# A third staging slot, an earlier end of the weight pieces, and more products behind the mixing steps

## The chip, the cores and the metric

The kernel runs on the 8 cores of one Trainium2 chip, and each core computes one of the 8 batch rows by itself. The time is the device time of the slowest core, in microseconds (us). Three executions of the kernel before took 280.32, 280.87 and 282.65 us; the median is 280.87 us.

## The reference: four stages on one row of 100 tokens

Per core there are 100 tokens of width 512 (`x`) and 1444 context vectors of width 512. All is float32. Each stage adds its output, times a gate, to `x`:

```
x = x + tanh(g_xattn[0]) * attention_with_16_heads(layernorm(x), context)
x = x + tanh(g_ffn[0])   * stream_mixing(layernorm(x))
x = x + tanh(g_xattn[1]) * single_head_attention(layernorm(x), context)
x = x + tanh(g_ffn[1])   * gated_feed_forward(layernorm(x))       # width 1376
```

The change lies in the second stage and in what is prepared beside it. The second stage sees the 512 features of a token as 4 streams of 128. For each token a 4x4 matrix is made doubly stochastic by 50 Sinkhorn steps, and the streams are mixed with it:

```
u = -logsumexp(Z + v, over columns);  v = -logsumexp(Z + u, over rows)      # 50 times
x_mixed[i] = sum over j of H_res[i, j] * x_stream[j]                         # i, j = 0..3
```

The third stage scores the tokens against the context and weighs the context rows by the softmax. The fourth computes `silu(x Wg) * (x Wu)`, and multiplies the result with `Wd`.

## The kernel before, in words

**One core, five engines, a program written out per engine.** The functions `sync`, `gpsimd`, `scalar`, `vector` and `tensor` hold what each engine does, in order; semaphores hold the engines together. An instruction that waits holds up all that stands behind it on its engine. The order of the work is thus the order of the lines.

**Pieces.** Float32 matrices are used as a high and a low part. A *piece* is one 128-partition slab of a matrix: 4 pieces of the transposed context (128 x 1444), then 8 that alternate between the gate and the up weights (128 x 1376), then 6 of the down weights. Each of the first 12 goes through three hands: SP issues its transfer into a staging slot (`stage`, L270), ACT writes the high part (`high_piece`, L1179), and POOL writes the low part (L1151) and raises `piece_lo`. There are two slots, so the transfer of piece i waits until the low part of piece i-2 is done. ACT and POOL take the first ten pieces while DVE runs the Sinkhorn steps, and pieces 10 and 11 later, beside the scores of the third stage.

**The Sinkhorn steps and the mixing.** DVE runs 99 normalisations one behind the other; the last (L1328) writes `t_sink` and raises `sunk`. Then the streams are mixed by two engines. DVE does 12 steps (L1361), one for each pair of a target stream 0 to 2 and a source stream; each raises `mixed`. POOL does the fourth target stream in four instructions (L1141 to L1144) and raises `pool_mixed`. In POOL's order these four stand behind piece 9. DVE then takes the statistics of the layer norm (L214) and centres `xn` in two halves (L237).

**PE around it.** PE multiplies the two weight matrices of the third stage with each other and then has nothing to do until the matrix is ready. Thirteen normalisations before the end it is woken, and runs `keep_clock`: products of the identity with itself whose results nobody reads (L279). There are 22 (`WARM_LOOP`), then a wait for `sunk`, and 14 more (`WARM_MIX`). Behind them `turn_halves` (L254) transposes `xn`, ACT copies it, 16 products and one small one (L1501, L1502) make the query-side matrix `f`, and the scores begin (L140).

**The context rows.** The weighing (L1536) needs the context in its untransposed form, in the tile `t_rows` of 12 slabs. Eight slabs are loaded during the first attention (`EARLY_ROWS`), the others behind the transfer of piece 7 (L1094, L1095).

Of the kernel before, what the change touches and what calls it, by code (L numbers as in the profile page):

```python
# [6 lines left out]
ACT = mybir.ActivationFunctionType  # L7
# [5 lines left out]
B, T, D, CTX = 8, 100, 512, 1444  # L13
# [98 lines left out]
NFC = len(FC)  # L112
# [2 lines left out]
NORMS = 1 + 2 * (SINKHORN_STEPS - 1)  # L115

PIECES = [("context", k) for k in range(NK)] + [(kind, k) for k in range(NK) for kind in ("gate", "up")] + [("down", i) for i in range((NFC + 1) // 2)]
STAGE_SLOTS = 2

EARLY_ROWS = 8  # L120
DOWN_PIECE = PIECES.index(("down", 0))

LATE_PIECE = DOWN_PIECE + STAGE_SLOTS
DVE_PIECES = tuple(range(DOWN_PIECE, DOWN_PIECE + 4))

NEAR_END = NORMS - 13
# [18 lines left out]
class Shared:  # L145
# [113 lines left out]

    def stage(self, sp, i):  # L260

        slot = self.raw[:, i % STAGE_SLOTS * CTX:(i % STAGE_SLOTS + 1) * CTX]
        kind, k = PIECES[i]
        if kind == "context":
            to, of = slot, self.a["ctxT"][:, k, :]
        elif kind == "down":
            to, of = slot[:, 0:2 * D].rearrange("p (f d) -> p f d", d=D), self.a["wdT"][256 * k:256 * (k + 1), :].rearrange("(f p) d -> p f d", p=128)
        else:
            to, of = slot[:, 0:FF], self.a["wgT" if kind == "gate" else "wuT"][:, k, :]
        sp.dma_start(to, of).then_inc(self.staged_in[i % STAGE_SLOTS], 16)  # L270

# [685 lines left out]
def later_stages(s):  # L957

    nc, a, ps, ident = s.nc, s.a, s.ps, s.ident
    with ExitStack() as stack:  # L960
        def sb(name, shape, dt=F32):
            return stack.enter_context(nc.sbuf_tensor("t_" + name, shape, dt))

        def sem(name):
            return s.sem("t_" + name)

        late_at = CTX + NF * T
        work = sb("work", [128, max(3 * NK * D, late_at + (NFC - 2 * STAGE_SLOTS) * D)])
        gate_hi, gate_lo, up_lo = (sb(n, [128, NK, FF], F32R) for n in ("gate_hi", "gate_lo", "up_lo"))
        rows = s.context_rows = sb("rows", [128, NF, D])  # L970
        raw = s.raw = sb("raw", [128, STAGE_SLOTS * CTX])
        xT = sb("xT", [128, NK, T])

        wq1, wk1 = s.w1 = [work[:, i * NK * D:(i + 1) * NK * D].rearrange("p (k n) -> p k n", n=D) for i in range(2)]
# [1 line left out]
        p, pT = work[0:T, 0:CTX], work[:, CTX:CTX + NF * T].rearrange("p (f t) -> p f t", t=T)  # L976
# [27 lines left out]
        f = wk1.rearrange("p k n -> p (k n)")[:, 0:NK * T].rearrange("p (k t) -> p k t", t=T)  # L1004
# [17 lines left out]
        z_ready, e_ready, shifted, sink_ready, pp_ready, base_chain = (  # L1022
            sem(n) for n in ("z_ready", "e_ready", "shifted", "sink_ready", "pp_ready", "base_chain"))

        piece_hi, piece_lo = sem("piece_hi"), sem("piece_lo")
        terms_done, terms_ready, combine_done, combined_ready, product_ready = (
            sem(n) for n in ("terms_done", "terms_ready", "combine_done", "combined_ready", "product_ready"))
        mixed, f_done, f_hi_ready, f_lo_ready, qbk_done = (sem(n) for n in ("mixed", "f_done", "f_hi_ready", "f_lo_ready", "qbk_done"))
# [42 lines left out]

        def piece_places(i):

            slot = raw[:, i % STAGE_SLOTS * CTX:(i % STAGE_SLOTS + 1) * CTX]
            kind, k = PIECES[i]
            if kind == "context":
                return slot, c_hi[:, k, :], c_lo[:, k, :]
            if kind == "gate":
                return slot[:, 0:FF], gate_hi[:, k, :], gate_lo[:, k, :]
            if kind == "up":  # L1080
                return slot[:, 0:FF], up_hi[:, k, :], up_lo[:, k, :]
            n = FC[2 * k][1]
            if i >= LATE_PIECE:
                slot = work[:, late_at + (i - LATE_PIECE) * 2 * D:]
            tiles = slice(2 * k, min(2 * k + 2, NFC))
            return slot[0:n, 0:(tiles.stop - tiles.start) * D].rearrange("p (f d) -> p f d", d=D), w_down_hi[0:n, tiles, :], w_down_lo[0:n, tiles, :]

        def sync(sp):
            for to, of in ((bq1[:, :], a["bq1"]), (bk1[:, :], a["bk1"])):
                sp.dma_start(to, of).then_inc(small_in, 16)  # L1090
            for i in range(STAGE_SLOTS, LATE_PIECE):
                if i == NK + 4:
                    full = CTX // 128
                    sp.dma_start(rows[:, EARLY_ROWS:full, :], a["ctx"][EARLY_ROWS * 128:full * 128, :].rearrange("(f p) d -> p f d", p=128)).then_inc(s.rows_in, 16)  # L1094
                    sp.dma_start(rows[0:CTX - full * 128, full, :], a["ctx"][full * 128:CTX, :]).then_inc(s.rows_in, 16)  # L1095
                if i == DOWN_PIECE:
                    sp.wait_ge(f_done, NK)
                    first, full = 2 * STAGE_SLOTS, FF // 128
                    tiles = work[:, late_at:late_at + (full - first) * D].rearrange("p (f d) -> p f d", d=D)
                    sp.dma_start(tiles, a["wdT"][first * 128:full * 128, :].rearrange("(f p) d -> p f d", p=128)).then_inc(late_in, 16)  # L1100
                    sp.dma_start(work[0:FF - full * 128, late_at + (full - first) * D:late_at + (full - first + 1) * D],
                                 a["wdT"][full * 128:FF, :]).then_inc(late_in, 16)
                sp.wait_ge(piece_lo, i - STAGE_SLOTS + 1)
                s.stage(sp, i)
            for h in range(2):
                half = slice(h * HALF, (h + 1) * HALF)
                sp.wait_ge(out_ready, h + 1)
                sp.dma_start(s.out[:, half], s.x[:, half]).then_inc(stored, 16)
            sp.wait_ge(stored, 32)

        def gpsimd(pool):
# [23 lines left out]
            pool.wait_ge(small_in, 32)  # L1135
            nc.gpsimd.tensor_tensor(bias_product[:, :], bq1[:, :], bk1[:, :], ALU.mult).then_inc(product_ready, 1)
            for i in range(len(PIECES)):
                if i == DOWN_PIECE - STAGE_SLOTS:

                    pool.wait_ge(sunk, 1)  # L1140
                    link(nc.gpsimd.tensor_tensor(base_term[:, :, :], xn_streams, sink[:, STREAMS - 1, :].unsqueeze(2).to_broadcast([T, STREAMS, SW]), ALU.mult))  # L1141
                    link(nc.gpsimd.tensor_tensor(base_term[:, 0:2, :], base_term[:, 0:2, :], base_term[:, 2:4, :], ALU.add))
                    link(nc.gpsimd.tensor_tensor(y[:, :], base_term[:, 0, :], base_term[:, 1, :], ALU.add))
                    nc.gpsimd.tensor_tensor(x_streams[:, STREAMS - 1, :], x_streams[:, STREAMS - 1, :], y[:, :], ALU.add).then_inc(pool_mixed, 1)  # L1144
                if i in DVE_PIECES:
                    continue
                of, high, low = piece_places(i)
                pool.wait_ge(piece_hi, i + 1)
                if i > DVE_PIECES[-1]:
                    pool.wait_ge(x_lo_ready, 2)  # L1150
                nc.gpsimd.tensor_tensor(low, of, high.bitcast(F32), ALU.subtract).then_inc(piece_lo, 1)  # L1151

        def scalar(act):
# [19 lines left out]
            def high_piece(i):  # L1173
                of, high, _ = piece_places(i)
                if i < LATE_PIECE:
                    act.wait_ge(*s.staged(i))
                else:
                    act.wait_ge(late_in, 32)
                nc.scalar.activation(high, of, ACT.Copy).then_inc(piece_hi, 1)  # L1179

            for i in range(DOWN_PIECE - STAGE_SLOTS):
                high_piece(i)
                if i > NK + 1:
                    k = i - NK - 2
                    act.wait_ge(combine_done, k + 1)
                    nc.scalar.activation(combined[:, k, :], ps[:, COMBINE_BANKS[k], :], ACT.Copy).then_inc(combined_ready, 1)
                if i == 2 * NK + 1:
                    act.wait_ge(terms_done, 1)
                    nc.scalar.activation(bias_terms[:, :, :], ps[:, TERM_BANK, 0:2 * NK].rearrange("p (v k) -> p v k", k=NK),
                                         ACT.Copy).then_inc(terms_ready, 1)  # L1190

            act.wait_ge(base_chain, 8)
            nc.scalar.activation(base_sum, x_streams[:, 0:STREAMS - 1, :], ACT.Copy).then_inc(base_held, 1)

            s.estimate_root(act, s.mv[:, 1:2], s.eps[:, 0:1], s.var_ready, 3, 2)
            for h, bank in enumerate(MIXED_BANKS):
# [2 lines left out]
            for m in range(NK):  # L1199
                act.wait_ge(f_ready, m + 1)  # L1200
                nc.scalar.activation(f_hi[:, m, :], f[:, m, :], ACT.Identity, bias=bias_terms[:, 0, m:m + 1]).then_inc(f_hi_ready, 1)
            for i in range(DOWN_PIECE - STAGE_SLOTS, DOWN_PIECE):
                high_piece(i)
            for c, (f0, n) in enumerate(SB):
                act.wait_ge(bias_ready, c // 2 + 1)
                nc.scalar.activation(p[:, f0:f0 + n], ps[0:T, SCORE_BANKS[c], 0:n], ACT.Exp, scale=float(D) ** -0.5, bias=bias[:, c // 2:c // 2 + 1],
# [246 lines left out]
        def tensor(pe):  # L1453
# [221 lines left out]
```

## Time and profile before

| what | value |
|---|---|
| median of three executions | 280.87 us |
| the profiled execution | 284.12 us |
| its longest core, core 4, first to last instruction | 282.2 us |
| the other cores | 277.8 to 281.5 us |
| busy on core 4: PE, DVE, ACT, POOL | 86%, 62%, 48%, 43% |

All traces shown are of that one profiled execution. Times in rows are us from the first instruction of the core that the row is of, so that rows of two cores are compared by differences only. A float32 product with 128 columns or fewer shows as two records of PE, so `x72` on line L279 are 36 products. "Granted clock" is the share of full TensorE speed: 1.00 is 2.4 GHz, 0.50 is 1.2 GHz. A bracket at the end of a row says how long the engine sat idle before it and whose instruction ended that.

### The profile page before, as it was taken

What the parts mean: (1) busy time and instruction counts of PE and PEld (TensorE: products, weight loads), DVE (VectorE), ACT (ScalarE), POOL (GpSimd) and SP (SyncE); (2) the same over time, 40 slices, a digit from 0 to 9 for tenths busy, and PEclk for the clock granted to TensorE, in tenths of its full rate; (3) what the DMA queues carried; (4) which work ended last, traced back from release to release, by engine and by line L of the source; (5) the groups of instructions that cost most, each with busy time, mean ns of one, the idle gap of its engine ahead of it and who ended that gap; (6) DMA issues with size and microseconds to landing.
All of it is one profiled execution on the core that took longest, in us unless ns stands there. A gap on an engine that the chain in (4) does not pass through costs nothing.

```text
span 282.2 us, 3875 instructions; the slowest of 8 cores (277.8 to 282.2 us)
## 1 busy us (share of the span) xinstructions
PE 242.1 (86%) x1346; PEld 209.9 (74%) x1346; DVE 174.1 (62%) x528; ACT 136.1 (48%) x261; POOL 121.3 (43%) x75
## 2 busy tenths in 40 slices
PE   7799799999999999999999899940006799999996
PEld 6699799998789998988897566620006797866795
DVE  2649524725669785794543588888888842882221
ACT  3649655444258775875987160031155025624120
POOL 8202745419116643534442029946776708005000
PEclk9689999999999999999999999995555979999999
DMA  6985412004700000000099500156374607400001
GB/s 152 282 272 170 140 23 103 0 0 139 309 0 2 0 0 0 3 0 2 3 311 308 186 1 0 22 191 186 120 257 159 200 2 257 143 0 2 0 0 31
DMA packets 10203, 28.08 MB, mean 99 GB/s; under 512 B 1432, under 2 KB 4832, under 8 KB 9800
## 3 DMA queue, kind: packets, MB, share of 16 engines
q1 hardware_dynamic: 10184, 27.83, 30.8%
q8 instruction: 11, 0.18, 0.3%
q14 instruction: 8, 0.07, 0.1%
HBM read 27.62 MB, written 0.20 MB: 99 GB/s over the span
## 4 chain that ended last, share of the span: by engine, by line
PE 63%; POOL 11%; DMA 9%; ACT 7%; DVE 6%; issue 2%; SPq 1%; POOLq 0%; DVEq 0%; ACTq 0%
PE ps L140 11%; PE ps L142 10%; PE ps L141 10%; PE ps L858 4%; PE ps L1536 4%; DMA t_raw<-in_wgT 3%; PE ps L917 3%; PE ps L914 3%; PE ps L915 3%; POOL t_halves L1151 2%; POOL t_gate_lo L1151 2%; POOL t_up_lo L1151 2%; DMA a_raw<-in_ctxT 2%; DMA t_raw<-in_ctxT 2%; PE ps L1502 2%
## 5 line engine op out<-in xcount | busy, mean ns | idle before, releaser
L523 POOL TENSOR_TENSOR a_early<-a_p,a_early 128x400 fp32r<-128x400 f32 x29 | 33.3, 1148 | 46.9 <-ACT a_early L633 46.7
L702 DVE TENSOR_REDUCE a_maxima<-ps 100x1 f32<-100x384 f32 (+1 forms) x64 | 34.6, 556 | 10.5 <-PE ps L858 9.5
L279 PE MATMUL ps<-ident 128*128 128x128 f32 x96 | 14.6, 323 | 29.1 <-DVE t_col_factors L1347 27.5
L279 PEld LDWEIGHTS ps<-ident 128*128 128x128 f32 x96 | 13.9, 234 | 29.5 <-DVE t_col_factors L1347 27.6
L642 ACT ACTIVATE a_p<-ps 128x400 f32<-128x400 f32 (+1 forms) x52 | 26.2, 503 | 15.9 <-PE ps L142 15.5
L502 POOL TENSOR_TENSOR a_wq_lo<-a_raw,a_wq_hi 128x1536 fp32r<-128x1536 f32 x4 | 14.0, 3505 | 32.9 <-ACT a_wq_hi L594 32.9
L633 ACT ACTIVATE a_early<-a_p 128x400 fp32r<-128x400 f32 (+1 forms) x52 | 27.5, 531 | 0.0
L686 DVE TENSOR_TENSOR a_k_lo<-ps,a_k_hi 96x384 fp32r<-96x384 f32 (+3 forms) x24 | 13.4, 558 | 15.8 <-ACT a_k_hi L559 15.5
L858 PE MATMUL ps<-a_k_hi,a_q_hi 96*100 96x384 f32 (+1 forms) x64 | 22.2, 350 | 0.6 <-DVE a_maxima L702 0.5
L140 PE MATMUL ps<-a_wkv_hi,a_early 128*128 128x384 f32 (+2 forms) x58 | 20.3, 349 | 0.0
L723 DVE TENSOR_TENSOR a_early<-a_p,a_early 128x400 fp32r<-128x400 f32 (+1 forms) x23 | 13.6, 590 | 10.5 <-ACT a_early L633 10.2
L1151 POOL TENSOR_TENSOR t_gate_lo<-t_raw,t_gate_hi 128x1376 fp32r<-128x1376 f32 x4 | 12.4, 3112 | 17.6 <-ACT t_gate_hi L1179 17.6
L142 PE MATMUL ps<-a_wkv_hi,a_early 128*128 128x384 f32 (+2 forms) x58 | 19.9, 343 | 0.0
L141 PE MATMUL ps<-a_wkv_lo,a_early 128*128 128x384 f32 (+2 forms) x58 | 19.9, 343 | 0.0
L1481 PE MATMUL ps<-t_work 128*128 128x512 f32 x32 | 17.7, 635 | 0.0
L140 PE MATMUL ps<-a_q_hi,a_k_hi 97*128 97x400 f32 x48 | 17.4, 362 | 0.0
L917 PE MATMUL ps<-a_early,a_v_hi 128*97 128x400 f32 x48 | 16.8, 350 | 0.0
L914 PE MATMUL ps<-a_early,a_v_hi 128*97 128x400 f32 x48 | 16.7, 348 | 0.0
L1179 ACT ACTIVATE t_halves<-t_raw 128x1444 fp32r<-128x1444 f32 (+1 forms) x6 | 7.6, 1284 | 18.7 <-DMA t_raw<-in_ctxT 18.4
L141 PE MATMUL ps<-a_q_lo,a_k_hi 97*128 97x400 f32 x48 | 16.6, 345 | 0.0
L142 PE MATMUL ps<-a_q_hi,a_k_lo 97*128 97x400 f32 x48 | 16.6, 345 | 0.0
L915 PE MATMUL ps<-a_early,a_v_lo 128*97 128x400 f32 x48 | 16.6, 345 | 0.0
(295 smaller groups left out, 658.1 us busy)
## 6 DMA issues: line engine op xcount, KB each, us to landing
a_raw<-in_wqT SPq DMA_DIRECT2D x4, 768.0 KB, 6.2
a_raw<-in_woT SPq DMA_DIRECT2D x1, 3072.0 KB, 12.9
t_raw<-in_ctxT SPq DMA_DIRECT2D x4, 722.0 KB, 9.0
t_raw<-in_wgT SPq DMA_DIRECT2D x4, 688.0 KB, 4.0
t_raw<-in_wuT SPq DMA_DIRECT2D x4, 688.0 KB, 4.1
t_rows<-in_ctx SPq DMA_DIRECT2D x1, 2048.0 KB
a_raw<-in_ctxT SPq DMA_DIRECT2D x8, 192.0 KB, 6.8
t_work<-in_wdT SPq DMA_DIRECT2D x1, 1536.0 KB, 7.0
```

The lines of the kernel that those rows point to most:

```text
L140: pe.matmul(out, a_hi, b_hi, start=start, stop=False)
L141: pe.matmul(out, a_hi, b_lo, start=False, stop=False)
L142: return pe.matmul(out, a_lo, b_hi, start=False, stop=stop)
L279: pe.matmul(self.ps[:, bank, 0:128], self.ident[:, :], self.ident[:, :], start=True, stop=True)
L523: nc.gpsimd.tensor_tensor(low, of, high.bitcast(F32), ALU.subtract).then_inc(p_lo_ready, 1)
L633: nc.scalar.activation(p_hi[0:n, g % P_RING, :], p[0:n, g % P_RING, :], ACT.Copy).then_inc(p_hi_ready, 1)
L642: nc.scalar.activation(p[0:n, g % P_RING, :], ps[0:n, SCORE_BANKS[g % S_BANKS], 0:GT], ACT.Exp, scale=scale).then_inc(exp_done, 1)
L702: nc.vector.tensor_reduce(maxima[:, i * G + g, c:c + 1], ps[0:T, turn_bank(use), 0:CHUNKS[c][1]], AX.X, ALU.max).then_inc(rough_max, 1)
L858: pe.matmul(bank[0:T, 0:n], q_hi[0:HD, kv * G + g, :], k_hi[0:HD, kv, k0:k0 + n], start=True, stop=True).then_inc(rough_done, 1)
L914: pe.matmul(out, v_hi[0:n, t, kv, :], p_hi[0:n, slot, :], start=t == 0, stop=False)
L917: pe.matmul(out, v_hi[0:n, t, kv, :], p_lo[0:n, slot, :], start=False, stop=t == NT - 1).then_inc(weighed, 1)
L1151: nc.gpsimd.tensor_tensor(low, of, high.bitcast(F32), ALU.subtract).then_inc(piece_lo, 1)
```

## The change

The staging slots become three. The third lies in the last part of `t_rows`, so only five slabs of the context rows are loaded early, and the other slabs after all 12 context, gate and up pieces are split. ACT and POOL take all 12 pieces ahead of the mixing. ACT's copy of `x` into PSUM, with which DVE begins to mix, moves from behind the last of these pieces to behind piece 4. On PE two products stand behind each of DVE's 12 mixing steps, and `WARM_MIX` falls from 14 to 6. The number of down-weight pieces that go through the slots stays two, under a name of its own.

```diff
-STAGE_SLOTS = 2
-
-EARLY_ROWS = 8
+STAGE_SLOTS = 3
+
+EARLY_ROWS = 5
...
-LATE_PIECE = DOWN_PIECE + STAGE_SLOTS
+STAGED_DOWN = 2
+LATE_PIECE = DOWN_PIECE + STAGED_DOWN
...
-WARM_START, WARM_LOOP, WARM_MIX, WARM_NORM = 6, 22, 14, 6
+WARM_START, WARM_LOOP, WARM_MIX, WARM_NORM = 6, 22, 6, 6
...
-        raw = s.raw = sb("raw", [128, STAGE_SLOTS * CTX])
+        raw = sb("raw", [128, 2 * CTX])
+
+        s.slots = [raw[:, 0:CTX], raw[:, CTX:2 * CTX], rows[:, :, :].rearrange("p f d -> p (f d)")[:, EARLY_ROWS * D:EARLY_ROWS * D + CTX]]
...
             for i in range(STAGE_SLOTS, LATE_PIECE):
-                if i == NK + 4:
+                sp.wait_ge(piece_lo, i - STAGE_SLOTS + 1)
+                s.stage(sp, i)
+                if i == LATE_PIECE - 1:
+                    sp.wait_ge(piece_lo, DOWN_PIECE)
                     full = CTX // 128
                     sp.dma_start(rows[:, EARLY_ROWS:full, :], a["ctx"][EARLY_ROWS * 128:full * 128, :].rearrange("(f p) d -> p f d", p=128)).then_inc(s.rows_in, 16)
                     sp.dma_start(rows[0:CTX - full * 128, full, :], a["ctx"][full * 128:CTX, :]).then_inc(s.rows_in, 16)
-                if i == DOWN_PIECE:
                     sp.wait_ge(f_done, NK)
...
-                sp.wait_ge(piece_lo, i - STAGE_SLOTS + 1)
-                s.stage(sp, i)
...
             for i in range(len(PIECES)):
-                if i == DOWN_PIECE - STAGE_SLOTS:
+                if i == DOWN_PIECE:
 
                     pool.wait_ge(sunk, 1)
...
-            for i in range(DOWN_PIECE - STAGE_SLOTS):
+            for i in range(DOWN_PIECE):
                 high_piece(i)
-                if i > NK + 1:
+                if NK + 1 < i < 2 * NK + 2:
...
+                if i == NK:
+                    act.wait_ge(base_chain, 8)
+                    nc.scalar.activation(base_sum, x_streams[:, 0:STREAMS - 1, :], ACT.Copy).then_inc(base_held, 1)
...
-
-            act.wait_ge(base_chain, 8)
-            nc.scalar.activation(base_sum, x_streams[:, 0:STREAMS - 1, :], ACT.Copy).then_inc(base_held, 1)
...
-            for i in range(DOWN_PIECE - STAGE_SLOTS, DOWN_PIECE):
-                high_piece(i)
...
             pe.wait_ge(sunk, 1)
+            for count in range(1, STREAMS * (STREAMS - 1) + 1):
+                pe.wait_ge(mixed, count)
+                s.keep_clock(pe, ROW_BANK, 2)
             s.keep_clock(pe, ROW_BANK, WARM_MIX)
             pe.wait_ge(terms_ready, 1)
             s.turn_halves(pe, 2, MIXED_BANKS)
```

PE between the woken stretch and the transposes of `xn`, before (`dve_chain` is the wake-up thirteen normalisations ahead, L254 the transposes):

```order
L279 MATMUL ps<-ident 128x128 [waits dve_chain]
L279 MATMUL ps<-ident 128x128 x21
L279 MATMUL ps<-ident 128x128 [waits t_sunk]
L279 MATMUL ps<-ident 128x128 x13
L254 MATMUL ps<-ident,xn 128x100 [waits rows_ready,t_terms_ready]
```

The same place in the changed kernel, where L280 and L255 are the lines of before's L279 and L254; rows in the middle that go on in the same pairs are left out:

```order
L280 MATMUL ps<-ident 128x128 [waits dve_chain]
L280 MATMUL ps<-ident 128x128 x21
L280 MATMUL ps<-ident 128x128 [waits t_mixed,t_sunk]
L280 MATMUL ps<-ident 128x128
L280 MATMUL ps<-ident 128x128 [waits t_mixed]
...
L280 MATMUL ps<-ident 128x128 x7
L255 MATMUL ps<-ident,xn 128x100 [waits rows_ready,t_terms_ready]
```

Behind the wait for `sunk` there were 14 products; now there are 30, 24 of them in pairs that each wait for one more mixing step.

POOL from piece 8 to the late down weights, before (`t_sunk` marks the first of the four mixing instructions):

```order
L1151 TENSOR_TENSOR t_gate_lo<-t_raw,t_gate_hi 128x1376 [waits t_piece_hi]
L1151 TENSOR_TENSOR t_up_lo<-t_raw,t_up_hi 128x1376 [waits t_piece_hi]
L1141 TENSOR_TENSOR t_branch<-xn,t_sink 100x512 [waits t_sunk]
L1142 TENSOR_TENSOR t_branch<-t_branch 100x256 [waits t_base_chain]
L1143 TENSOR_TENSOR t_y<-t_branch 100x128 [waits t_base_chain]
L1144 TENSOR_TENSOR x<-x,t_y 100x128 [waits t_base_chain]
L1151 TENSOR_TENSOR t_gate_lo<-t_raw,t_gate_hi 128x1376 [waits t_piece_hi]
L1151 TENSOR_TENSOR t_up_lo<-t_raw,t_up_hi 128x1376 [waits t_piece_hi]
L1151 TENSOR_TENSOR t_halves<-t_work,t_halves 128x1024 [waits t_x_lo_ready,t_piece_hi]
```

POOL from piece 8 on in the changed kernel:

```order
L1154 TENSOR_TENSOR t_gate_lo<-t_rows,t_gate_hi 128x1376 [waits t_piece_hi]
L1154 TENSOR_TENSOR t_up_lo<-t_raw,t_up_hi 128x1376 [waits t_piece_hi]
L1154 TENSOR_TENSOR t_gate_lo<-t_raw,t_gate_hi 128x1376 [waits t_piece_hi]
L1154 TENSOR_TENSOR t_up_lo<-t_rows,t_up_hi 128x1376 [waits t_piece_hi]
L1144 TENSOR_TENSOR t_branch<-xn,t_sink 100x512 [waits t_sunk]
L1145 TENSOR_TENSOR t_branch<-t_branch 100x256 [waits t_base_chain]
L1146 TENSOR_TENSOR t_y<-t_branch 100x128 [waits t_base_chain]
L1147 TENSOR_TENSOR x<-x,t_y 100x128 [waits t_base_chain]
L1154 TENSOR_TENSOR t_halves<-t_work,t_halves 128x1024 [waits t_x_lo_ready,t_piece_hi]
```

Pieces 10 and 11 moved from behind the four mixing instructions to ahead of them.

SP's queue from the transfer of piece 9 on, before:

```order
L270 DMA t_raw<-in_wuT 128x1376 [waits t_piece_lo]
L1100 DMA t_work<-in_wdT 128x6x512 [waits t_f_done]
L1101 DMA t_work<-in_wdT 96x512
L270 DMA t_raw<-in_wdT 128x2x512 [waits t_piece_lo] x2
L1108 DMA out<-x 100x256 [waits t_out_ready] x2
```

The same in the changed kernel, from the transfer of piece 11 on:

```order
L271 DMA t_rows<-in_wuT 128x1376 [waits t_piece_lo]
L271 DMA t_raw<-in_wdT 128x2x512 [waits t_piece_lo] x2
L1100 DMA t_rows<-in_ctx 128x6x512 [waits t_piece_lo]
L1101 DMA t_rows<-in_ctx 36x512
L1105 DMA t_work<-in_wdT 128x6x512 [waits t_f_done]
L1106 DMA t_work<-in_wdT 96x512
L1111 DMA out<-x 100x256 [waits t_out_ready] x2
```

The last context rows moved behind all 12 pieces and two down pieces, and these two now stand ahead of the wait for `f`.

## Rows read from the trace of the kernel before

**Rows 1.** The profile's page, its first line: span, instructions, the cores' range.

```profile
span 282.2 us, 3875 instructions; the slowest of 8 cores (277.8 to 282.2 us)
```

**Rows 2.** Timeline of core 4, DVE: start, us, line, instruction, count, idle before.

```profile
220.37 0.17 DVE L1328 TENSOR_TENSOR t_sink<-ps,t_norm_factors 100x16 f32<-100x16 f32 x1
220.68 2.42 DVE L1361 SCALAR_TENSOR_TENSOR ps<-xn,t_sink,ps 100x128 f32<-100x128 f32 x9
223.01 0.85 DVE L1361 SCALAR_TENSOR_TENSOR x<-xn,t_sink,ps 100x128 f32<-100x128 f32 x3
224.15 0.75 DVE L214 BATCH_NORM_STATS2 stats<-x 100x6 f32<-100x256 f32 x2 [0.28 <-POOL x L1144]
```

**Rows 3.** Timeline of core 4, PE, from the wake-up to the first score.

```profile
214.14 10.05 PE L279 MATMUL ps<-ident 128*128 128x128 f32 x72 [27.52 <-DVE t_col_factors L1347]
225.68 0.57 PE L254 MATMUL ps<-ident,xn 100*128 100x100 f32 x4 [1.49 <-DVE xn L237]
226.56 1.10 PE L1502 MATMUL ps<-t_xT,t_work 128*128 128x100 f32 x8 [0.32 <-ACT t_xT L1198]
231.97 0.45 PE L140 MATMUL ps<-t_halves,t_f_hi 128*100 128x512 f32 x1
```

**Rows 4.** L1502 by stretch, core 4: PE busy (records), PEld busy, granted clock, DMA.

```profile
228.10:231.40 3.30, 3.30 (x18) 3.30 (x17) 0.50 0.00 0
```

**Rows 5.** L279 by stretch, core 4, the same columns.

```profile
218.00:223.00 5.00, 5.00 (x47) 5.00 (x46) 1.00 0.57 161
```

**Rows 6.** Timeline of core 3, DVE and PE, the same places as rows 2 and 3.

```profile
217.73 0.17 DVE L1328 TENSOR_TENSOR t_sink<-ps,t_norm_factors 100x16 f32<-100x16 f32 x1
222.79 0.56 PE L254 MATMUL ps<-ident,xn 100*128 100x100 f32 x4 [0.99 <-DVE xn L237]
223.67 1.10 PE L1502 MATMUL ps<-t_xT,t_work 128*128 128x100 f32 x8 [0.32 <-ACT t_xT L1198]
227.46 0.46 PE L140 MATMUL ps<-t_halves,t_f_hi 128*100 128x512 f32 x1
```

**Rows 7.** POOL's pieces on core 4, 177 to 221 us, grouped: busy, mean ns, idle.

```profile
L1151 POOL TENSOR_TENSOR t_halves<-t_raw,t_halves 128x1444 fp32r<-128x1444 f32 x4 | 13.0, 3278 | 3.8 <-ACT t_halves L1179 3.8
L1151 POOL TENSOR_TENSOR t_gate_lo<-t_raw,t_gate_hi 128x1376 fp32r<-128x1376 f32 x3 | 9.3, 3095 | 7.4 <-ACT t_gate_hi L1179 7.4
L1151 POOL TENSOR_TENSOR t_up_lo<-t_raw,t_up_hi 128x1376 fp32r<-128x1376 f32 x3 | 9.3, 3086 | 0.8 <-ACT t_up_hi L1179 0.8
```

**Rows 8.** Timeline of core 4, POOL: first pieces, first and last mixing instruction.

```profile
177.72 6.43 POOL L1151 TENSOR_TENSOR t_halves<-t_raw,t_halves 128x1444 fp32r<-128x1444 f32 x2
221.14 1.03 POOL L1141 TENSOR_TENSOR t_branch<-xn,t_sink 100x512 f32<-100x512 f32 x1
223.59 0.45 POOL L1144 TENSOR_TENSOR x<-x,t_y 100x128 f32<-100x128 f32 x1
```

**Rows 9.** The staging transfers (L270) of core 4, issue to landing.

```profile
DMA to landing us min/median/max: 3.8/4.2/14.0
```

**Rows 10.** Timeline of core 4, ACT: one high part, as long as its like.

```profile
195.31 1.35 ACT L1179 ACTIVATE t_gate_hi<-t_raw 128x1376 fp32r<-128x1376 f32 x1 [5.59 <-DMA t_raw<-in_wgT]
```

**Rows 11.** Timeline of core 4, PE: the first weighing of context rows.

```profile
241.47 1.94 PE L1536 MATMUL ps<-t_rows,t_work 128*100 128x256 f32 x8
```

**Rows 12.** Timeline of core 1, DVE and PE.

```profile
210.06 11.18 PE L279 MATMUL ps<-ident 128*128 128x128 f32 x72 [27.53 <-DVE t_col_factors L1347]
216.28 0.17 DVE L1328 TENSOR_TENSOR t_sink<-ps,t_norm_factors 100x16 f32<-100x16 f32 x1
227.62 0.46 PE L140 MATMUL ps<-t_halves,t_f_hi 128*100 128x512 f32 x1
```

**Rows 13.** Timeline of core 2, DVE and PE.

```profile
219.03 0.17 DVE L1328 TENSOR_TENSOR t_sink<-ps,t_norm_factors 100x16 f32<-100x16 f32 x1
231.25 0.46 PE L140 MATMUL ps<-t_halves,t_f_hi 128*100 128x512 f32 x1
```

**Rows 14.** Timeline of core 4, DVE: the last update of the third stage.

```profile
252.95 0.48 DVE L207 SCALAR_TENSOR_TENSOR x<-ps,t_gain,x 100x256 f32<-100x256 f32 x1 [0.81 <-PE ps L1536]
```

More of the change, by code:

```diff
@@ L260, in stage @@
     def stage(self, sp, i):
-        slot = self.raw[:, i % STAGE_SLOTS * CTX:(i % STAGE_SLOTS + 1) * CTX]
+        slot = self.slots[i % STAGE_SLOTS]
         kind, k = PIECES[i]
@@ L967, in later_stages @@
         late_at = CTX + NF * T
-        work = sb("work", [128, max(3 * NK * D, late_at + (NFC - 2 * STAGE_SLOTS) * D)])
+        work = sb("work", [128, max(3 * NK * D, late_at + (NFC - 2 * STAGED_DOWN) * D)])
         gate_hi, gate_lo, up_lo = (sb(n, [128, NK, FF], F32R) for n in ("gate_hi", "gate_lo", "up_lo"))
         rows = s.context_rows = sb("rows", [128, NF, D])
-        raw = s.raw = sb("raw", [128, STAGE_SLOTS * CTX])
+        raw = sb("raw", [128, 2 * CTX])
+        s.slots = [raw[:, 0:CTX], raw[:, CTX:2 * CTX], rows[:, :, :].rearrange("p f d -> p (f d)")[:, EARLY_ROWS * D:EARLY_ROWS * D + CTX]]
         xT = sb("xT", [128, NK, T])
@@ L1072, in piece_places @@
         def piece_places(i):
-            slot = raw[:, i % STAGE_SLOTS * CTX:(i % STAGE_SLOTS + 1) * CTX]
+            slot = s.slots[i % STAGE_SLOTS]
             kind, k = PIECES[i]
@@ L1095, in sync @@
                     sp.dma_start(rows[0:CTX - full * 128, full, :], a["ctx"][full * 128:CTX, :]).then_inc(s.rows_in, 16)
-                if i == DOWN_PIECE:
                     sp.wait_ge(f_done, NK)
-                    first, full = 2 * STAGE_SLOTS, FF // 128
+                    first, full = 2 * STAGED_DOWN, FF // 128
                     tiles = work[:, late_at:late_at + (full - first) * D].rearrange("p (f d) -> p f d", d=D)
```

## The prediction

> **What bounds the kernel now.** I read the spans first: the longest core of the profiled execution lasts 282.2 us, the shortest 277.8 [rows 1]. The execution itself took 284.12 us, and the median of the three timed ones is 280.87, so this one is 3.25 us longer than the median. The reader should see that one core ends late here, and that its lateness is there before the place of the change: core 4 writes `t_sink` by 220.37 + 0.17 = 220.54, core 3 by 217.90 and core 1 by 216.45 [rows 2, 6, 12].
>
> I call that moment S and count from it, core by core. The timeline gives three parts of what follows. DVE's own 12 mixing steps run from 220.68 to 223.86, and the statistics begin at 224.15, after 0.28 us of idle that POOL's last mixing instruction ended [rows 2]. So POOL, which begins its four at 221.14 and not at S, is late by only those 0.28 us on core 4 [rows 2, 8]. The end of S is set by DVE's Sinkhorn steps, which the change does not touch.
>
> Then PE. Its keep-clock products end at 224.19, it idles 1.49 us for `xn`, transposes at 225.68, starts `f` at 226.56 and the scores at 231.97, which is S + 11.43 [rows 3]. The reader should see that `f` takes 5.41 us here and 3.79 on core 3, from 223.67 to 227.46 [rows 3, 6]. On core 4 the granted clock fell to 0.50 (1.2 GHz) in the middle of `f`, after the 1.49 us of idle; 18 records take 3.30 us there [rows 4]. Core 3, with 0.99 us of idle, kept its clock and was at the scores at S + 9.56 [rows 6]. From the scores on the chain of waits is PE's to the end of the weighing: DVE waits 0.81 us for PE at the last update [rows 14].
>
> **The change, part by part.**
>
> *The pieces.* POOL starts them at 177.72. A context piece costs 3.28 us, a gate or up piece 3.09, and within the first ten POOL idles 3.8 + 7.4 + 0.8 = 12.0 us for ACT, that is for transfers [rows 7, 8]. A transfer lands 4.2 us after its issue in the median [rows 9], and the high part takes 1.35 [rows 10]. With three slots a slot comes round in 4.2 + 1.35 + 3.09 and an estimated 0.2 for three signals, 8.8 us, while POOL needs 9.3 for three pieces; POOL would be the bound. Twelve pieces are 4 x 3.28 + 8 x 3.09 = 37.8 us, so they end at 215.6 without idle, 5.0 us before S. Two more pieces (6.2 us of POOL, 2.7 of ACT) thus fit into the idle time that goes. If that cover were gone, POOL's mixing would begin late; the second rival prices it. What I gain here is POOL's start at S: at most 0.28 us on core 4.
>
> *ACT's copy into PSUM* lies between two high parts, ahead of each of which ACT idles for transfers (5.59 us in one row [rows 10]): nothing.
>
> *SP's queue.* The last context rows go past five transfers to behind the twelfth piece, near 216, and the weighing needs them at 241.47 [rows 11]. The slowest staging transfer landed after 14.0 us [rows 9], so they have 25 us for at most 14: nothing. The two down pieces move ahead of SP's wait for `f`, the rest keeps its place behind `f`. Pieces 10 and 11 leave ACT and POOL during the scores, where PE is the bound: nothing.
>
> *PE's products.* Here lies the term that counts. At full clock 47 records, two or three of them cut by the window's edges, stand in 5.00 us [rows 5]: 0.112 us a record, 0.223 a product of two records. The nine first mixing steps take 2.42 us [rows 2], 0.27 a step. Two products take 0.45. So PE falls behind from the first step, and 30 products run as one block. The first step ends 0.14 + 0.27 = 0.41 after S; with 0.17 for the signal to PE (an estimate, from xn to its transpose in the same rows), the block begins at S + 0.58 and ends at S + 0.58 + 30 x 0.223 = S + 7.27. Before, `xn` was ready and transposed at S + 5.14 on core 4 and S + 4.89 on core 3 [rows 2, 3, 6]. So the transposes, which stand behind the block in PE's order, begin 2.1 to 2.4 us later, and DVE's earlier statistics are worth nothing. The bounds of the block: nothing beyond before if products kept up with the steps; 13.4 us, twice as much, if PE were at 1.2 GHz, against which stands that the granted clock was 1.00 from 218 on [rows 5]. I take 6.7, from the rows of the same product at the same place.
>
> The Trainium skill's page "TensorE: Matmul & The Clock Gate", section "Back-to-back issue gap", gives about 81 ns for each pair of weight load and product at 128 columns in a sustained stream. By that figure 30 products of two records would be an estimated 4.9 us, and the scores on core 4 would start at S + 10.1, 1.3 us earlier than before. The rows' 112 ns are of this very stream, and I go by them.
>
> *What the products give back.* PE has no idle stretch ahead of the transposes now; what is left is the 0.32 us for ACT's copy [rows 3]. So I expect the clock to hold, as on core 3, and `f` to take 3.79 us. From transposes to `f` it is 0.88 on both cores [rows 3, 6].
>
> *Sum.* S to scores: 0.58 + 6.69 + 0.88 + 3.79 = 11.94 us on every core whose clock rises in time. Core 4: +0.51. Core 2 had 12.05 [rows 13]: -0.1. Core 3 had 9.56: +2.4. Core 1 had 11.17; its 36 products took 11.18 us, not 10.05 [rows 12, 3], so its 22nd ends at about 210.06 + 11.18 - 0.28 + 0.11 - 14 x 0.223 = 217.95, S + 1.5, and the block begins 0.92 later: +1.7. In the profiled execution the longest core gains 0.5: 284.6. The timed median has no core that late, by its 3.25 us less, so any of these kinds can be its longest. I take the mean of the four, **+1.1 us, 282.0**.
>
> **Rivals.**
>
> *The products cost nothing.* If PE kept pace with DVE, or the block ended before `xn`, the scores would start at core 3's S + 9.56 everywhere, 1.9 earlier on core 4: 279.0. For it: the held clock on core 3. Against it: 0.223 a product against 0.27 a step for two. The Trainium skill's page "TensorE: Matmul & The Clock Gate", by the section quoted above, points this way.
>
> *The transfers bind, and POOL mixes late (slower).* If the third slot gave no more pieces per microsecond, the ninth to twelfth would come at before's pace: from 184.15 to 221.14 for eight, 4.62 each [rows 8]. Three pieces end at 187.4; nine more at 229.0, S + 8.5. The four mixing instructions take 2.90 (221.14 to 224.04), and 1.64 us later PE transposes: S + 13.0. PE would be idle from S + 7.27, so `f` falls to the slow clock: 0.88 + 5.41 more, S + 19.3, +7.9 us: 288.8. It decides only once POOL's mixing begins after 7.27 - 1.64 - 2.90, S + 2.7, so 7.7 us of idle among the pieces stay free. For it: 12.0 us of such idle before. Against it: a cycle of 8.8 for 9.3.
>
> *The clock falls all the same.* Then `f` costs 5.41, 1.62 more than in the sum: 283.6. For it: the 0.32 us for ACT's copy remain between transposes and `f` [rows 3], and cores 2 and 4 lost the clock near there; against it: core 3 had the same 0.32 and 0.99 more [rows 6].
>
> *The change does not move the end:* what the block costs, the held clock and POOL's start give back on the longest core, as cores 2 and 4 show: 280.9 to 281.4. This is the low end of my forecast.
>
> **How the numbers follow.** A difference of under 1%, 2.8 us, I count as no change; a measurement of this kernel can hardly tell less. Forecast, block and held clock, 280.8 (core 2's -0.1) to 283.3 (core 3's +2.4): 0.77. Products free, 279.0: 0.07. Clock falls, 283.6: 0.10. POOL late, 288.8: 0.06. The range 279.9 to 283.6 leaves out the free products and the late POOL and a few of the forecast's edges. Faster by over 1% (below 278.1) would need more than the best case gives: 0.03. Slower by over 1% (above 283.7): the late POOL, a part of the fallen clock, the top of the forecast: 0.13. Within 1%: 0.84.
>
> **What would show it.** Right: L280 as one block of records to about S + 7.3, with the pairs 0.45 apart and not 0.27; transposes at once behind it; granted clock 1.00 through `f`, and 3.8 us for it; twelve POOL pieces before S with under 5 us of idle; POOL's first mixing instruction within 0.2 us of S. Wrong: idle of PE between the pairs (then the products are cheaper than I think), a row of `f` at 0.50, POOL's twelfth piece past S + 2.7, or DVE idle ahead of the statistics by more than 0.3 us. If the scores start at S + 11.9 and the time still falls, the gain is behind the scores, where I see none.

## The result, and the profile after

The changed kernel takes 283.49 us (median of 21 runs, 281.60 to 285.15). The kernel before, over its own 21 runs, has a median of 282.57, not the 280.87 of the first three. The ratio of the two is **1.0062, with a 95% interval of 1.0040 to 1.0084**: slower, by 1.1 to 2.4 us, 1.75 at the centre. That is less than 1%, but clear of no change. The ratio is not the quotient of the two medians; these lie only 0.92 us apart. Ratios and mean spans in this document leave out executions in which the cores of one die ran longer at a lower granted clock, or which took over 1.5% longer than the fastest of their kernel.

As before, S is the moment at which DVE has written `t_sink`. The changed kernel's page has a longest core of almost the length of before's [rows 1]:

```profile
span 281.4 us, 3940 instructions; the slowest of 8 cores (278.9 to 281.4 us)
```

The timeline of that core, core 1, DVE (start, us, engine, line, instruction, count), to set beside [rows 2]:

```profile
218.83 0.17 DVE L1329 TENSOR_TENSOR t_sink<-ps,t_norm_factors 100x16 f32<-100x16 f32 x1
219.14 2.42 DVE L1362 SCALAR_TENSOR_TENSOR ps<-xn,t_sink,ps 100x128 f32<-100x128 f32 x9
221.47 0.86 DVE L1362 SCALAR_TENSOR_TENSOR x<-xn,t_sink,ps 100x128 f32<-100x128 f32 x3
222.36 0.75 DVE L215 BATCH_NORM_STATS2 stats<-x 100x6 f32<-100x256 f32 x2
223.40 0.62 DVE L238 TENSOR_SCALAR xn<-x,mv 100x256 f32<-100x256 f32 x2
```

S is 218.83 + 0.17 = 219.00. The statistics follow the twelfth step without idle, at S + 3.36; the wait for POOL is gone. `xn` is written by 223.40 + 0.62 = 224.02, S + 5.02.

PE on the same core, from the wake-up to the first score, to set beside [rows 3]:

```profile
212.60 6.85 PE L280 MATMUL ps<-ident 128*128 128x128 f32 x44 [27.53 <-DVE t_col_factors L1348]
219.64 6.94 PE L280 MATMUL ps<-ident 128*128 128x128 f32 x60 [0.18 <-DVE ps L1362]
226.41 0.51 PE L255 MATMUL ps<-ident,xn 100*128 100x100 f32 x4
227.27 1.11 PE L1506 MATMUL ps<-t_xT,t_work 128*128 128x100 f32 x8 [0.35 <-ACT t_xT L1201]
231.06 0.46 PE L141 MATMUL ps<-t_halves,t_f_hi 128*100 128x512 f32 x1
```

The second row is the change: 60 records, 30 products, in one block from S + 0.64 to the transposes at S + 7.41. There is no idle in it, so PE never waits for a mixing step after the first. `xn` lies ready for 2.39 us (224.02 to 226.41) before PE turns it. In [rows 3] PE waited for `xn`; here `xn` waits for PE. From the transposes on all is as on core 3 of before [rows 6]: `f` takes 231.06 - 227.27 = 3.79 us, and the scores start at S + 12.05 (12.06 from the rounded rows).

The granted clock of the block and of `f` (columns as in [rows 4], lines L280 and then L1506):

```profile
219.70:226.30 6.60, 6.60 (x59) 6.60 (x60) 1.00 0.24 88
```

```profile
227.00:231.20 4.20, 3.87 (x32) 3.73 (x32) 1.00 0.01 4
```

Both stretches stand at 1.00 (2.4 GHz). The row of 0.50 in [rows 4] has no counterpart on any of the eight cores.

POOL's timeline on core 1, first two pieces, the twelfth, and the first mixing instruction, to set beside [rows 8]:

```profile
176.18 6.43 POOL L1154 TENSOR_TENSOR t_halves<-t_raw,t_halves 128x1444 fp32r<-128x1444 f32 x2
210.33 3.08 POOL L1154 TENSOR_TENSOR t_up_lo<-t_rows,t_up_hi 128x1376 fp32r<-128x1376 f32 x1
219.08 1.04 POOL L1144 TENSOR_TENSOR t_branch<-xn,t_sink 100x512 f32<-100x512 f32 x1 [5.67 <-DVE t_sink L1329]
```

Twelve pieces run from 176.18 to 213.41 with no idle shown between them, where ten had 12.0 us of it [rows 7]. POOL then waits 5.67 us for S, and mixes at S + 0.08. The staging transfers of core 1 (L271), beside [rows 9]:

```profile
DMA to landing us min/median/max: 3.7/4.0/14.3
```

On this core they land no later than on core 4 of before. But there are never three under way at once in this stretch: SP issues one each time that POOL ends a piece, at 195.18, 198.23 and 201.28 for example, some 3.05 us apart, and so at most two overlap, as before. What the third slot gives is that a transfer can be issued one piece earlier.

### The profile page after: what moved, and what is told of

Same layout as the page of the kernel before. It is cut to its first block, busy times and chain, and to the rows that moved or that the text cites. A ratio compares the mean times of both kernels' runs of the same rounds, so it can differ in the third digit from the quotient of the medians.

```text
span 281.4 us, 3940 instructions; the slowest of 8 cores (278.9 to 281.4 us)
## 1 busy us (share of the span) xinstructions
PE 241.7 (86%) x1378; PEld 209.3 (74%) x1378; DVE 174.3 (62%) x528; ACT 136.2 (48%) x261; POOL 120.9 (43%) x75
## 4 chain that ended last, share of the span: by engine, by line
PE 64%; DVE 23%; ACT 5%; issue 3%; DMA 2%; SPq 1%; DVEq 0%; ACTq 0%
PE ps L141 11%; PE ps L143 10%; PE ps L142 10%; DVE t_row_factors L1348 4%; DVE t_col_factors L1348 4%; PE ps L1540 4%; PE ps L859 4%; DVE t_col_scan L1341 3%; DVE t_row_scan L1341 3%; PE ps L918 3%; PE ps L915 3%; PE ps L916 3%; PE ps L280 2%; DMA a_raw<-in_ctxT 2%; PE ps L1553 2%
## 5 line engine op out<-in xcount | busy, mean ns | idle before, releaser
L280 PE MATMUL ps<-ident 128*128 128x128 f32 x128 | 18.3, 310 | 29.2 <-DVE t_col_factors L1348 27.5
L280 PEld LDWEIGHTS ps<-ident 128*128 128x128 f32 x128 | 17.5, 223 | 29.8 <-DVE t_col_factors L1348 27.6
L141 PE MATMUL ps<-a_wkv_hi,a_early 128*128 128x384 f32 (+2 forms) x58 | 20.2, 349 | 0.0
L724 DVE TENSOR_TENSOR a_early<-a_p,a_early 128x400 fp32r<-128x400 f32 (+1 forms) x23 | 13.6, 590 | 10.4 <-ACT a_early L634 10.1
L1154 POOL TENSOR_TENSOR t_halves<-t_work,t_halves 128x1024 fp32r<-128x1024 f32 (+1 forms) x2 | 3.7, 1872 | 33.4 <-DVE t_f_lo L1432 33.4
L141 PE MATMUL ps<-a_q_hi,a_k_hi 97*128 97x400 f32 x48 | 17.4, 362 | 0.0
L560 ACT ACTIVATE a_k_hi<-ps 96x384 fp32r<-96x384 f32 (+3 forms) x24 | 11.7, 488 | 7.8 <-PE ps L143 4.8
```

Of the source, the lines that this page charges most:

```text
L141: pe.matmul(out, a_hi, b_hi, start=start, stop=False)
L280: pe.matmul(self.ps[:, bank, 0:128], self.ident[:, :], self.ident[:, :], start=True, stop=True)
```

## Reading eight cores instead of one

Core by core the stretch from S to the first score differs, by the clock and by POOL's lateness. So I read it on all eight cores of each profiled execution: start of the first L141 (L140 in kernels made from before) less the end of `t_sink`. The kernel before was profiled three times and the change twice. A second number needs no trace of the stretch: the mean span of the eight cores over the timed executions (before: 277.64 us in 24 of its 29 executions beside the first four experiments, 278.39 in 19 of 23 beside the next four). The two differ by 0.75 us, so this number is compared within its own set; the spans of before beside the change itself are not on record, and the change stands against both.

| kernel | S to scores, mean of 8 cores (least to most), us | cores with `f` at 0.50 | less before's 10.50 | mean core span less before's | ratio to before (95%) |
|---|---|---|---|---|---|
| before, first profile | 10.97 (9.55 to 12.05) | 5 | | | |
| before, second | 10.14 (9.56 to 11.19) | 2 | | | |
| before, third | 10.40 (9.55 to 14.09) | 2 | | | |
| change | 12.31 (12.05 to 12.74) | 0 | +1.81 | 279.69: +1.3 to +2.1 | 1.0062 (1.0040 to 1.0084) |
| change, second | 12.22 (12.05 to 12.88) | 0 | +1.72 | | |
| staging alone | 10.17 (9.55 to 11.19) | 3 | -0.33 | -0.15 | 0.9983 (0.9955 to 1.0010) |
| products alone | 12.23 (12.05 to 12.68) | 0 | +1.73 | +1.98 | 1.0062 (1.0032 to 1.0091) |
| one product a step | 9.68 (9.55 to 9.94) | 0 | -0.82 | -0.60 | 0.9970 (0.9941 to 0.9998) |
| three a step | 14.90 (14.73 to 15.48) | 0 | +4.40 | +4.59 | 1.0135 (1.0092 to 1.0178) |
| one a step, none after | 10.17 (9.55 to 11.19) | 3 | -0.33 | -0.23 | 0.9990 (0.9954 to 1.0026) |
| two slots | 19.85 (18.74 to 21.40) | 8 | +9.35 | +9.05 | 1.0322 (1.0271 to 1.0373) |
| one a step, earlier loop | 9.56 (9.55 to 9.56) | 0 | -0.94 | -0.80 | 0.9945 (0.9914 to 0.9975) |

10.50 is the mean of before's three. Scores to the end take 50.24 to 50.42 us on every core of every kernel here, so behind the scores nothing moved. The time is that of the longest core, and not a mean over cores; but in all profiles but that of staging alone the longest core is one whose S came late (218.1 to 221.3, where most cores have 216 to 218), mostly with a stretch like any other core's. So the longest core is chosen by its S and not by its stretch, as far as these profiles show, and the mean answers the ratio: +1.76 us of 282.57 is 0.62%. That it does so to the last digit is luck. The three executions of before differ by up to 0.83 us in their means, so 10.50 is known to some 0.25 us (an estimate from their scatter).

## The experiments

The question was which half of the change costs the time, and why. My theory: the 30 products in PE's order hold the transposes back; the staging costs nothing and gives little. Rivals: the staging itself costs (transfers, SP's new order), or PE loses something else in the loop.

**e1_staging_alone** keeps the third slot and takes the products out.

```diff
-WARM_START, WARM_LOOP, WARM_MIX, WARM_NORM = 6, 22, 6, 6
+WARM_START, WARM_LOOP, WARM_MIX, WARM_NORM = 6, 22, 14, 6
...
-            for count in range(1, STREAMS * (STREAMS - 1) + 1):
-                pe.wait_ge(mixed, count)
-                s.keep_clock(pe, ROW_BANK, 2)
```

> The change without its products: third slot, all 12 pieces ahead of the mixing, ACT's copy moved, but 14 products behind sunk as before and none behind the steps. Theory (the loss is the block of 30 products in PE's order): transposes at S + 4.9 on every core, POOL's mixing at S + 0.1, the clock still falls in f on some cores; 0.2 to 0.5 us faster than before, ratio 0.998 to 1.000. Rival (the loss comes from the staging, by transfers, the moved context rows or the pieces): as slow as the change, ratio 1.004 to 1.008.

280.58 against 281.33 us, ratio 0.9983 (0.9955 to 1.0010): not told from before. Its longest core, 5, in the timelines of DVE and PE:

```profile
216.76 0.17 DVE L1329 TENSOR_TENSOR t_sink<-ps,t_norm_factors 100x16 f32<-100x16 f32 x1
210.53 9.85 PE L280 MATMUL ps<-ident 128*128 128x128 f32 x72 [27.54 <-DVE t_col_factors L1348]
221.82 0.56 PE L255 MATMUL ps<-ident,xn 100*128 100x100 f32 x4 [1.44 <-DVE xn L238]
223.86 4.47 PE L1503 MATMUL ps<-t_xT,t_work 128*128 128x100 f32 x24
228.12 0.46 PE L141 MATMUL ps<-t_halves,t_f_hi 128*100 128x512 f32 x1
```

POOL is in time on all eight cores and the transposes begin at S + 4.89 on all. But the last 24 records of `f` take 4.47 us here and 2.84 where the clock holds: after 1.44 us of idle this core lost it, as did two others, with the same idle; the five that kept it had 0.04 to 1.19. So the staging gives what POOL's lateness had cost, and leaves the clock as uncertain as it was.

**e2_products_alone** puts the loop into the kernel before, with its two slots.

```diff
-WARM_START, WARM_LOOP, WARM_MIX, WARM_NORM = 6, 22, 14, 6
+WARM_START, WARM_LOOP, WARM_MIX, WARM_NORM = 6, 22, 6, 6
...
+            for count in range(1, STREAMS * (STREAMS - 1) + 1):
+                pe.wait_ge(mixed, count)
+                s.keep_clock(pe, ROW_BANK, 2)
```

> Only the products on the kernel before: two behind each mixing step and 6 after, two slots and POOL's order as before. Theory: transposes at S + 7.4 (up to S + 8.1 where the clock rises late), f at full clock in 3.8 us, scores at S + 12.0 to 12.7; ratio 1.004 to 1.008, as the whole change. Rival (staging): ratio 0.998 to 1.002.

282.36 us, ratio 1.0062 (1.0032 to 1.0091), the change's own. Core 4, the longest:

```profile
218.49 0.17 DVE L1328 TENSOR_TENSOR t_sink<-ps,t_norm_factors 100x16 f32<-100x16 f32 x1
226.07 0.51 PE L254 MATMUL ps<-ident,xn 100*128 100x100 f32 x4
230.72 0.46 PE L140 MATMUL ps<-t_halves,t_f_hi 128*100 128x512 f32 x1
```

S + 7.41 and S + 12.06 again. The whole loss is the products'. Nor does the third slot give anything beside them: with PE's block ending at S + 7.4, nobody waits for POOL, whose mixing begins at S + 0.44 at the latest in this profile. That a POOL 2 us late, as once in before, would cost nothing either is argued and not shown.

**e3_one_per_step** and **e4_three_per_step** change the number of products behind each step, and nothing else of size.

```diff
-WARM_START, WARM_LOOP, WARM_MIX, WARM_NORM = 6, 22, 6, 6
+WARM_START, WARM_LOOP, WARM_MIX, WARM_NORM = 6, 22, 5, 6
...
-                s.keep_clock(pe, ROW_BANK, 2)
+                s.keep_clock(pe, ROW_BANK, 1)
```

```diff
-                s.keep_clock(pe, ROW_BANK, 2)
+                s.keep_clock(pe, ROW_BANK, 3)
```

> The change with one product behind each step and 5 after (17 for 30). Theory: one product (0.223 us) is shorter than a step (0.26), so PE waits for DVE, the last of the 17 ends near S + 4.8, transposes at S + 4.9 to 5.0, the clock holds, scores at S + 9.6 to 9.7 where the clock rises in time; 2.4 us less than the change, ratio to before 0.993 to 0.997. Rival (products cost nothing, loss elsewhere): as the change, 1.004 to 1.008. Second rival (gaps of 0.04 between single products let the clock fall): f at 5.4 us, ratio 0.999 to 1.002.

> The change with three products behind each step (42 for 30). Theory: 12 more products of 0.223 us stand ahead of the transposes, 2.7 us more than the change on every core; transposes at S + 10.1, ratio to before 1.014 to 1.018. Rival: as the change, 1.004 to 1.008.

One a step: 281.09 us, 0.9970 (0.9941 to 0.9998). Three: 284.78, 1.0135 (1.0092 to 1.0178), its centre a little under what I had expected. Core 2 of the one, then core 3 of the other, DVE and PE:

```profile
219.00 0.17 DVE L1329 TENSOR_TENSOR t_sink<-ps,t_norm_factors 100x16 f32<-100x16 f32 x1
219.81 4.35 PE L280 MATMUL ps<-ident 128*128 128x128 f32 x34 [0.43 <-DVE ps L1362]
224.07 0.56 PE L255 MATMUL ps<-ident,xn 100*128 100x100 f32 x4
226.11 2.84 PE L1506 MATMUL ps<-t_xT,t_work 128*128 128x100 f32 x24
228.73 0.46 PE L141 MATMUL ps<-t_halves,t_f_hi 128*100 128x512 f32 x1
```

```profile
217.91 0.17 DVE L1329 TENSOR_TENSOR t_sink<-ps,t_norm_factors 100x16 f32<-100x16 f32 x1
218.71 9.62 PE L280 MATMUL ps<-ident 128*128 128x128 f32 x84 [0.24 <-DVE ps L1362]
228.16 0.51 PE L255 MATMUL ps<-ident,xn 100*128 100x100 f32 x4
```

The transposes stand at S + 4.90 with one, 7.41 with two, 10.08 with three. From two to three that is 2.67 us for 12 more products, 0.223 each, the duration read from [rows 5]. From one to two it is not 13 x 0.223 = 2.9 but 2.51, because one product (0.223 us) fits within a step (0.27 at most) and then `xn` decides, not PE. And with one, `f` still keeps the clock on all eight cores.

**e5_one_per_step_none_after** takes away the products between the last step and `xn`.

```diff
-WARM_START, WARM_LOOP, WARM_MIX, WARM_NORM = 6, 22, 6, 6
+WARM_START, WARM_LOOP, WARM_MIX, WARM_NORM = 6, 22, 0, 6
...
-                s.keep_clock(pe, ROW_BANK, 2)
+                s.keep_clock(pe, ROW_BANK, 1)
```

> The change with one product behind each step and none after (12 for 30). Theory: the last product ends near S + 3.6, PE idles 1.2 us for xn, transposes at S + 4.9 as in the kernel with 5 products after; the clock falls in f on some cores (scores at S + 11.2 there, S + 9.6 elsewhere), because PE's idle ahead of the transposes is what cost the kernel before its clock. Ratio 0.997 to 1.000, up to 0.5 us over the kernel with 5 after. Rival (the products in the mixing alone hold the clock): 1.00 through f on all 8 cores, scores at S + 9.6.

282.68 against 282.64 us, 0.9990 (0.9954 to 1.0026). PE on core 1, one of three that lost the clock:

```profile
222.35 0.56 PE L255 MATMUL ps<-ident,xn 100*128 100x100 f32 x4 [1.02 <-DVE xn L238]
224.40 4.47 PE L1506 MATMUL ps<-t_xT,t_work 128*128 128x100 f32 x24
```

Here 1.02 us of idle came before the fall. Core 0 had the same idle and kept its clock:

```profile
225.95 0.56 PE L255 MATMUL ps<-ident,xn 100*128 100x100 f32 x4 [1.02 <-DVE xn L238]
228.00 2.84 PE L1506 MATMUL ps<-t_xT,t_work 128*128 128x100 f32 x24
```

So the length of the idle does not decide alone. What differs is when the clock rose: at S - 2.95 or earlier on the three cores that lost it, at S - 2.69 or later on the five that kept it. The five products behind the steps, 1.1 us in all, fill the idle, and with them no core of 16 (e3 and e8) lost the clock, against three of 8 here. They cost nothing where the clock rose in time, since PE has only `xn` to wait for; on three cores of e3, where it rose late, the transposes came 0.2 to 0.4 us later.

**e6_two_slots** is the changed order of pieces without the third slot: the rival on POOL, as a kernel.

```diff
-STAGE_SLOTS = 3
+STAGE_SLOTS = 2
```

> The change with the two slots of before: all 12 pieces ahead of the mixing, 30 products, context rows as in the change. Theory (the third slot is what brings POOL in time): pieces come at 4.4 to 4.6 us each as before, POOL's mixing begins near S + 8 to S + 10, well past S + 2.7, transposes 4.5 us later, the clock falls while PE idles, scores at S + 18 to S + 21; ratio 1.025 to 1.040. Rival (the third slot gives nothing, moved rows alone made room): POOL at S, ratio 1.004 to 1.008.

291.94 us, 1.0322 (1.0271 to 1.0373). Core 1, POOL's last piece and first mixing instruction, then PE:

```profile
226.12 3.09 POOL L1154 TENSOR_TENSOR t_up_lo<-t_raw,t_up_hi 128x1376 fp32r<-128x1376 f32 x1 [0.94 <-ACT t_up_hi L1182]
229.17 1.04 POOL L1144 TENSOR_TENSOR t_branch<-xn,t_sink 100x512 f32<-100x512 f32 x1
```

```profile
233.71 0.90 PE L255 MATMUL ps<-ident,xn 100*128 100x100 f32 x4 [4.88 <-DVE xn L238]
240.68 0.46 PE L141 MATMUL ps<-t_halves,t_f_hi 128*100 128x512 f32 x1
```

S is 221.26 there: POOL mixes at S + 7.9, PE idles 4.88 us, `f` takes 5.9 us here and 5.7 to 7.0 on the eight cores, and the scores begin at S + 19.4. The prediction's rival had S + 8.5 and S + 19.3. This is what the third slot prevents, and it pays only for the other half of its own change: the longer row of pieces ahead of the mixing.

**e8_earlier_loop_end** has one product a step and four fewer ahead of S.

```diff
-WARM_START, WARM_LOOP, WARM_MIX, WARM_NORM = 6, 22, 6, 6
+WARM_START, WARM_LOOP, WARM_MIX, WARM_NORM = 6, 18, 5, 6
...
-                s.keep_clock(pe, ROW_BANK, 2)
+                s.keep_clock(pe, ROW_BANK, 1)
```

> One product behind each step, 5 after, and 18 for 22 products ahead of sunk. Theory: on cores whose clock rises late the 22 ran past S by up to 1.5 us and put the transposes at S + 5.1 to 5.3; 4 fewer take 0.9 us at full clock, so transposes at S + 4.9 on all cores; the others idle up to 1.4 us around S. Against the kernel with 22: 0 to 0.2 us faster, ratio to before 0.993 to 0.998. Rival (the idle around S costs the clock): a row of f at 0.50 on some cores, ratio 0.998 to 1.002.

281.34 against 282.64 us, **0.9945 (0.9914 to 0.9975)**: faster than both kernels. Core 5:

```profile
219.69 0.17 DVE L1329 TENSOR_TENSOR t_sink<-ps,t_norm_factors 100x16 f32<-100x16 f32 x1
224.76 0.56 PE L255 MATMUL ps<-ident,xn 100*128 100x100 f32 x4
229.43 0.46 PE L141 MATMUL ps<-t_halves,t_f_hi 128*100 128x512 f32 x1
```

All eight cores start the scores at S + 9.56, what the best core of before had [rows 6]. PE idles up to 1.37 us around S there, and no core lost the clock for it. Against e3 it is not told apart by time: the intervals overlap.

**e7_before_again**, **e9_before_third** and **e10_change_second** are unchanged kernels, for second and third looks at the clock.

> The kernel before once more, for another profiled execution of 8 cores. What the prediction took as a mean over kinds of core: if its 5 of 8 cores with a fallen clock in f were typical, 4 to 6 of 8 again, and S to scores 11.0 on the mean; if that execution was unlucky, 1 to 3 of 8 and a mean near 10.2, and the change's loss against it is 1.8 and not 1.1 us. Ratio 1.000.

> The kernel before, a third profiled execution. In the two so far the clock fell in f on 5 and on 2 of 8 cores, and S to scores was 10.97 and 10.14 us on the mean of the cores. Theory (the number of such cores changes from one execution to the next, and the mean over executions sets the change's price): 2 to 5 cores, mean 10.1 to 11.0. Rival (the count belongs to the kernel, the second execution was an exception): 5 cores again, mean 10.9 to 11.0.

> The change, a second profiled execution. Theory: S to scores 12.05 us on cores whose clock rises early, up to 12.8 on those where it rises late (2 to 5 of 8), mean 12.2 to 12.5, no fallen clock in f on any core. Rival (the held clock was chance): f at 5.4 us on some cores, mean over 12.6.

Their times are single executions (283.62, 286.21 and 285.29 us); what counts are the first lines of the table. Before lost the clock on 5, 2 and 2 of 8 cores, the change on none of 16. The costliest case is core 2 of before's third profile, PE:

```profile
226.23 0.56 PE L254 MATMUL ps<-ident,xn 100*128 100x100 f32 x4 [2.72 <-DVE xn L237]
229.32 5.05 PE L1502 MATMUL ps<-t_xT,t_work 128*128 128x100 f32 x24
234.15 0.46 PE L140 MATMUL ps<-t_halves,t_f_hi 128*100 128x512 f32 x1
```

POOL mixed 1.63 us late there, PE idled 2.72, and `f` took 7.04 us, all at the low clock: S + 14.09.

## Why the prediction was right or wrong

**Right: the block and its price.** Forecast S + 7.27 for its end; transposes at S + 7.41 (0.14 later) on the ten cores of 16 whose clock rose in time. The figure of the Trainium skill's page "TensorE: Matmul & The Clock Gate", section "Back-to-back issue gap", about 81 ns for a pair, would have put the scores at an estimated S + 10.1. The trace does not agree: 60 records took 6.94 us, some 0.116 each, and the scores came at S + 12.05.

**Right: the clock held, and `f` takes 3.79 us**, on all 16 cores of two profiles. The scores came 0.11 after the forecast's S + 11.94 on those ten cores, and 0.28 to 0.94 after it on the six others.

**Right: POOL.** No idle among the pieces, end at S - 5.59 (forecast 5.0), mixing at S + 0.08 on every core. The sizes in [rows 7 to 10] were enough for that, and e6 bore out the price of the other case.

**Right: the moves at no cost.** The last context rows go out at 213.44, and the first weighing on core 1 starts at 240.55:

```profile
213.44 0.37 SPq L1100 DMA_DIRECT2D t_rows<-in_ctx  x1
240.55 1.94 PE L1540 MATMUL ps<-t_rows,t_work 128*100 128x256 f32 x8
```

That is 9.49 us behind the first score, 240.55 - 231.06; before it was 241.47 - 231.97 = 9.50 [rows 3, 11].

**Wrong: "I take the mean of the four, +1.1 us".** The term was mis-sized, at both ends. The four cores had S to scores of 11.43, 12.05, 9.56 and 11.17 before, a mean of 11.05, and I let the change start from there. They came from one execution, in which 5 of 8 cores had lost the clock and POOL was 1.94 us late on core 1; over three executions the mean is 10.50. Which execution had been profiled was a draw. That is 0.55 us that I counted as given back and that was not there to give. On the other side I had 12.17 (11.94, and 0.92 more on one core of four); measured were 12.31 and 12.22, with a late rise on 4 and 2 cores of 8, by 0.17 to 0.83 us, so another 0.09. Together 12.26 - 10.50 = +1.76 us for +1.12. By the two medians alone the loss would be 0.92 and the forecast close; the ratio, the stretches of 40 cores, and the spans of the products alone (+1.98 within their own set) all say more.

In these terms the undisturbed stretch is 9.56. Before pays 0.94 on top, for lost clocks and a late POOL. The change pays 2.70: 2.52 for transposes at 7.41 and not 4.89, and the late rises.

**Wrong: "a measurement of this kernel can hardly tell less" than 1%.** With up to 21 runs of each the interval is 0.44% wide, and so the loss, which I had called no change at 0.84, is a measured one. The forecast of +1.1 us stands at the lower end of that interval (0.40% of 282.57). The range did hold the median (283.49 in 279.9 to 283.6), by 0.1 us, but that says little: before's own median, from which the range was counted, had moved from 280.87 to 282.57.

**The rivals.** That the products cost nothing fell with the first row of the block. The clock's fall did not come. POOL late by the 8 us of that rival came only with two slots (e6). "The change does not move the end" took the longest core to be one like 2 and 4, which had lost the clock; it was wrong by the same count of cores.

**Left open:** why the same kernel loses the clock on five cores in one execution and on two in the next. The traces show one step of it. Here are cores 5 and 1 of before's first profile, in that order, in the stretch 213.3 to 216 (line L279, columns as in [rows 4]); S is 216.57 on the one and 216.45 on the other:

```profile
213.30:216.00 2.70, 2.70 (x27) 2.70 (x26) 1.00 0.47 143
213.30:216.00 2.70, 2.70 (x15) 2.70 (x15) 0.50 0.38 90
```

Core 5, whose clock had risen by then, ran almost twice as many records, was through its products sooner, idled 1.44 us, and lost the clock in `f`. Core 1 idled 1.71 us, because POOL was late, and kept it. Why the clock rises at different times on different cores is what stays open. Why S itself lies between 216 and 221 us was not looked into; no kernel here changed it.

## What to carry to other kernels

Work that is there to keep a clock stands in the same in-order queue as the work it is for: give it less time than the step that it stands behind (0.223 us for a step of 0.27), and put the rest where the engine waits anyway. A second product per step cost 2.5 us a core; with one, and five behind the last step, the clock held just as well and the kernel became the faster one. And where cores of one execution differ by their clock, a mean over a few of them is a draw: count the cores that fell, in more than one execution, before their loss is booked as a gain.

## What the runs showed of the hardware

- In the three profiles of before, the nine cores that lost the clock are those that came to the last of their 72 product records soonest, at S + 3.17 to 3.38. The fifteen that kept it came to it at S + 3.33 to 4.50. PE had been woken at S - 6.40 on all 24, and the granted clock rose to 1.00 at S - 3.46 to S - 2.70 on the nine and at S - 2.81 to S - 0.35 on the fifteen. An earlier rise thus ended the products sooner, and it went, but for one core, with a fall in `f`.
- Where products stood up to the transposes (the change, e2, e3, e4, e8), the clock rose over as wide a stretch, S - 3.55 to S - 0.25, and none of 48 cores lost it.
- A fallen clock cost 1.62 us in `f` on eight of those nine cores (5.41 for 3.79), and 3.25 us on the ninth, after 2.72 us of idle.
- The staging transfers of the change's core 1 landed in 4.0 us in the median, those of before's core 4 in 4.2 [rows 9], with at most two under way at once while the weight pieces are split.
